# A two-layer ViT tower on one core: new orders in the second attention's pairs, and its images' means taken by VectorE from turned tokens

## The chip, the cores and the metric

The kernel runs on one core of one Trainium2 chip. The metric is the device time of one execution in microseconds: 686.94 us, the median of 3 runs (686.46 to 687.92).

## The reference, cut to what matters

128 images of 64x64 pixels become 16 patch tokens each, plus one class token: 2176 tokens of 128 numbers. Two layers follow, each an attention block and a top-2 mixture of experts (8 and 16 experts). The change lies in the second layer's attention and in the layer norms behind it:

```python
pooled = x.mean(axis=1)                      # x: normed tokens, mean over an image's 17
h1 = relu(pooled @ ps_w1.T + ps_b1); h2 = relu(h1 @ ps_w2.T + ps_b2)
logits = h2 @ ps_w3.T + ps_b3 + pattern_bias # 3 weights of an image, softmax(/0.3)
...                                          # sparse mask: the top 11 of 17 scores of a row
attn = softmax(masked); out = (attn @ v) @ proj_w.T + proj_b
h = h + attention(layernorm(h))
h = h + ffn(layernorm(h))                    # ffn itself: x + moe(norm(x)) + ff(norm(moe(...)))
```

The call `ffn(layernorm(h))` returns its own input z, the normed h, as a residual, so the output holds h + z; the router reads u, which is z normed again.

## The kernel before, in words

All engines run programs of their own and meet at semaphores; nothing plans the order, it is written by hand. Layer 2 holds the tokens as 19 tiles of 119 rows (7 images each; TT is 119). In `attention1` the tiles are handled in two ways.

**Lead-in.** Five chunks (CHUNKS: four of 4 tiles, one of 3). VectorE adds the experts' outputs of layer 1 and takes moments (L1559 to L1568), ScalarE negates the means (L1218), GpSimd makes the scale and shift (L714), ScalarE norms (L1223), TensorE turns the tiles and multiplies each with `own_mean` to get the sums of its images (L895 to L906), ScalarE copies the turned chunk out (L1233). Between them go the projections and the spread keys of pairs 0 and 1. Then `pattern`: ScalarE copies the pooled means (L1266), three small products follow on TensorE with a Relu of ScalarE between each two (L945, L1264), VectorE takes the logits (L1570) and, within pair 0, the gates (L1577). TensorE starts pair 0's scores only after `pattern`.

**Pairs.** Ten pairs (DUOS: nine of 2 tiles, one of 1), in a software pipeline that every engine walks with its own list of steps. With p the pair at the head: 
- TensorE (L1022): scores(p, 0), project(p-2), scores(p, 1), projections(p+2), turn_out(p-3), turn_probs(p-1, 0), route_products(p-3), turn_probs(p-1, 1), probs_values(p-1).
- ScalarE (L1344): norm_out(p-3), take_heads(p-2), take_projections(p+2), take_out(p-3), take_probs(p-1, 0), four spread_keys(p+2), negate_out(p-2), take_probs(p-1, 1), four spread_keys(p+2), exp(p).
- VectorE (L1673): sums(p-1), residual(p-2), sparse_keys(p), drop_keys(p), shift(p), add_normed(p-3).
- GpSimd (L764): spread_probs(p-1), which is two products L738, and norm_out(p-2), a chain of small operations.

The links between them: sums(p-1) waits for exp(p-1); spread_probs for sums; turn_probs for spread_probs (L961); take_heads for probs_values (L1298); project for take_heads (L987); residual for project (L1648); exp(p) for shift(p) (L1323); turn_out(p-3) for norm_out(p-3) and for residual(p-2) (L1001).

Then come `route(1)` on VectorE, `scatter(1)` on GpSimd (38 indirect DMAs, L792), beside it the shared expert (L1132, L1844), and the routed experts. SyncE's queue loads the second expert weights when VectorE has announced `experts_added` (L616).

Of the kernel before, what the change touches and what calls it, by code (L numbers as in the profile page):

```python
# [28 lines left out]
P = 128  # L29
D = 128  # L30
# [94 lines left out]
def vit_tower(nc, a, out):  # L125

    with ExitStack() as ctx:
# [102 lines left out]
        for name, n in (("L0_tok_b", D), ("cls_tok", D), ("L0_attn_b_proj", D), ("L0_ffn_router_b", 8),  # L230
# [28 lines left out]
        own_mean = sb("own_mean", [TT, IPT])  # L259
# [5 lines left out]
        mhalf = sb("mhalf", [P, 5])  # L265
# [20 lines left out]
        in_ve, in_rs, in_neg, in_shift, out_ve, out_rs, out_neg, out_shift, out_var, out_ve2, out_rs2, drop_gate = (  # L286
            sb(n, [TT, TILES[1]]) for n in ("in_ve", "in_rs", "in_neg", "in_shift", "out_ve", "out_rs", "out_neg",
                                            "out_shift", "out_var", "out_ve2", "out_rs2", "drop_gate"))
# [16 lines left out]
        def sem(name):  # L305
# [14 lines left out]
        in_moments, in_negated, in_rstd, in_xn, in_turned = (  # L320
            sem(n) for n in ("in_moments", "in_negated", "in_rstd", "in_xn", "in_turned"))
# [8 lines left out]
        oT_sb, v_zeroed, out_moments, out_negated, out_rstd = (  # L330
            sem(n) for n in ("oT_sb", "v_zeroed", "out_moments", "out_negated", "out_rstd"))
        z_sb, u_sb, uT_ps, uT_sb, logit1_ps = (
            sem(n) for n in ("z_sb", "u_sb", "uT_ps", "uT_sb", "logit1_ps"))
# [133 lines left out]

        def z_pair(p):
            return Rb[0:TT, 2 * (p % 2):2 * (p % 2) + 2, :]

        def z_of(p, g):
            return Rb[0:TT, 2 * (p % 2) + g, :]
# [164 lines left out]
        def _(pool):  # L637
# [12 lines left out]
            seq.mark(pool.memset(mhalf[:], -0.5))  # L650
            seq.mark(pool.memset(eps[:], EPS))
# [28 lines left out]
            seq.sync()  # L680
            seq.mark(pool.tensor_scalar(own_mean[:], own[:], 1.0 / SEQ, None, ALU.mult))
# [29 lines left out]
            def attention1():  # L711
                pool.wait_ge(rows_loaded, 16 * 8)

                def norm_in(c):  # L714

                    lo, hi = CHUNKS[c]
                    n, at = hi - lo, slice(lo, hi)
                    pool.wait_ge(in_moments, c + 1)
                    seq.step(pool.tensor_tensor(in_ve[:, at], in_mv[:, at, 1], eps[0:TT, 0:n], ALU.add))
                    seq.step(pool.tensor_tensor(in_rs[:, at], in_ve[:, at], mhalf[0:TT, 0:n], ALU.pow))  # L720
                    pool.wait_ge(in_negated, c + 1)
                    pool.tensor_tensor(in_shift[:, at], in_neg[:, at], in_rs[:, at], ALU.mult).then_inc(in_rstd, 1)
# [21 lines left out]
                def norm_out(p):  # L744
# [88 lines left out]
        def _(pe):  # L833
# [56 lines left out]
            def attention1():  # L890
# [4 lines left out]
                def turn_chunk(c):  # L895
# [4 lines left out]
                    for t in range(lo, hi):  # L900
                        pe.transpose(bank(c % 2)[:, TT * (t - lo):TT * (t - lo + 1)], xn_of[c % 2][0:TT, t - lo, :],
                                     ident[0:TT, 0:TT])
                    for t in range(lo, hi):
                        ins = pe.matmul(bank(6)[:, IPT * t:IPT * (t + 1)], xn_of[c % 2][0:TT, t - lo, :], own_mean[:],
                                        start=True, stop=True)
# [39 lines left out]
                def pattern():  # L945
                    pe.wait_ge(pooled_sb, 1)
# [995 lines left out]
```

## Time and profile before

| | |
|---|---|
| median of 3 runs | 686.94 us |
| profiled execution | 686.65 us |
| its span | 684.9 us, so 1.75 us lie around it |
| PE / DVE / ACT / POOL busy | 417.0 / 324.9 / 248.7 / 299.7 us |
| busiest line in the pairs by time of one: L738 POOL | 19 x 1840 ns |

The engine names are the profile's: PE is TensorE, PEld its weight load, DVE VectorE, ACT ScalarE, POOL GpSimd. Times in rows are microseconds from the start of the span, then the length; an x count joins neighbours of one line. A bracket says how long the engine had been idle and what ended it. PEclk is the granted TensorE clock as a share of 2.4 GHz.

### The profile page before, as it was taken

The page shows a single profiled execution, that of the slowest core. Times are in us where ns is not written, and L with a number is a line of the kernel's source. Part 1 is how long each engine was busy: PE and PEld are TensorE (multiplying, and loading weights), DVE is VectorE, ACT ScalarE, POOL GpSimd, SP SyncE. Part 2 cuts the span into 40 slices and gives each one's busy share as a digit, 9 for nine tenths or more (in the row PEclk, how much of TensorE's full clock was granted, in tenths as well). Part 3 has the DMA queues.
Part 4 walks back from the last instruction along what each step waited for, and adds up shares of the span by engine and source line. Part 5 has one row for each costly group of instructions (what it writes and reads, how often), then busy time and mean ns, then how long its engine had stood idle before and what let it go on. Part 6 is the DMA issues. An engine that isn't in the chain of part 4 may idle for free. (4 is left out here: it accounts for less than half of the span.)

```text
span 684.9 us, 11793 instructions
## 1 busy us (share of the span) xinstructions
PE 417.0 (61%) x3268; PEld 359.9 (53%) x3269; DVE 324.9 (47%) x1078; ACT 248.7 (36%) x715; POOL 299.7 (44%) x399
## 2 busy tenths in 40 slices
PE   5960800039988825747587567380019999993497
PEld 5930600028888825535466456260019888883266
DVE  1698770014443339068677763670003444441961
ACT  0050300015566615626646724230005545451242
POOL 4287427754444424214453453167743444442210
PEclk9995555559999975568887965595559999997699
DMA  8996944112111222600000000101121122212301
GB/s 325 364 180 136 263 192 122 49 48 60 58 48 56 49 77 79 245 1 1 1 1 1 2 0 1 62 25 41 41 56 43 56 58 62 62 46 67 92 17 50
DMA packets 53290, 53.75 MB, mean 78 GB/s; under 512 B 10141, under 2 KB 48837, under 8 KB 52101
## 3 DMA queue, kind: packets, MB, share of 16 engines
q1 hardware_dynamic: 46853, 42.87, 22.0%
q0 software_dynamic: 6400, 10.42, 4.9%
q8 instruction: 18, 0.29, 0.2%
q14 instruction: 19, 0.16, 0.1%
HBM read 34.53 MB, written 18.73 MB: 78 GB/s over the span
## 5 line engine op out<-in xcount | busy, mean ns | idle before, releaser
L1378 ACT ACTIVATE scratch<-M,expert_b 128x128 f32<-128x128 f32 x360 | 101.5, 371 | 129.3 <-PE M L1066 129.2
L816 POOL DMA_INDIRECT expert_out<-scratch,rows_now x90 | 86.9, 965 | 90.4 <-DVE scratch L1820 80.3
L1066 PE MATMUL M<-scratch 128*128 128x128 f32 x720 | 102.8, 288 | 10.7 <-DVE scratch L1800 8.9
L1076 PE MATMUL PS<-region,scratch 128*128 x720 | 96.8, 278 | 10.9 <-ACT scratch L1378 9.5
L1066 PEld LDWEIGHTS M<-scratch 128*128 128x128 f32 x720 | 90.2, 197 | 20.0 <-issue 7.8
L1076 PEld LDWEIGHTS PS<-region,scratch 128*128 128x128 f32 x720 | 87.6, 192 | 13.5 <-issue 13.3
L792 POOL DMA_INDIRECT expert_in<-normed,choice x72 | 74.5, 1035 | 23.0 <-issue 21.5
L1059 PE MATMUL PS<-identity,scratch 128*128 128x128 f32 x90 | 14.8, 287 | 100.7 <-DMA scratch<-expert_in 100.7
L1059 PEld LDWEIGHTS PS<-identity,scratch 128*128 128x128 f32 x90 | 11.1, 148 | 101.2 <-DMA scratch<-expert_in 54.0
L738 POOL TENSOR_TENSOR scratch<-packed_heads,own_inverse 119x952 f32<-119x952 f32 x19 | 34.6, 1840 | 55.1 <-DVE own_inverse L1643 55.1
L1800 DVE COPY scratch<-region 128x512 f32 x90 | 41.6, 465 | 34.8 <-PE M L1066 29.4
L1378 ACT ACT_TABLE_LOAD x10 | 12.8, 1283 | 73.8 <-PE M L1066 73.8
L1820 DVE TENSOR_TENSOR scratch<-PS,scratch 128x128 f32 (+1 forms) x49 | 14.3, 291 | 46.0 <-PE PS L1076 45.3
L993 PE MATMUL PS<-proj_T,scratch 128*119 128x128 f32 x76 | 16.5, 383 | 28.6 <-ACT scratch L1301 28.6
L1794 DVE TENSOR_SCALAR scratch<-PS,in_norm 128x512 f32<-128x512 f32 (+1 forms) x13 | 10.1, 778 | 48.6 <-PE PS L1059 48.1
L1820 DVE TENSOR_TENSOR scratch<-PS,region 128x128 f32 (+1 forms) x41 | 11.9, 291 | 44.2 <-PE PS L1076 44.2
L993 PEld LDWEIGHTS PS<-proj_T,scratch 128*119 128x119 f32 x76 | 13.7, 265 | 31.7 <-ACT scratch L1301 31.7
L1258 ACT ACTIVATE region<-M,head_rows 128x238 f32<-128x238 f32 (+1 forms) x80 | 29.9, 506 | 0.0
L844 PE MATMUL M<-heads,region 128*128 128x128 f32 x192 | 24.9, 298 | 7.3 <-DMA region<-in_x_dram 7.3
L1797 DVE COPY scratch<-PS 128x512 f32<-128x512 f32 (+1 forms) x11 | 7.2, 655 | 46.0 <-PE PS L1059 45.5
L844 PEld LDWEIGHTS M<-heads,region 128*128 128x128 f32 x192 | 24.4, 212 | 7.2 <-issue 4.6
L689 POOL TENSOR_TENSOR var_eps<-mean_var,eps 119x4 f32<-119x4 f32 (+5 forms) x14 | 2.8, 203 | 56.5 <-DVE mean_var L1448 29.9
(251 smaller groups left out, 827.7 us busy)
## 6 DMA issues: line engine op xcount, KB each, us to landing
region<-in_L_ffn_ew_dram SPq DMA_DIRECT2D x2, 4096.0 KB, 14.5
expert_in<-packed_heads SPq DMA_DIRECT2D x11, 516.0 KB, 11.7
scratch<-expert_in SPq DMA_DIRECT2D x22, 258.0 KB
region<-in_L_ffn_w_dram SPq DMA_DIRECT2D x2, 2048.0 KB, 23.7
region<-in_x_dram SPq DMA_DIRECT2D x2, 1920.0 KB, 16.0
region<-expert_out SPq DMA_DIRECT2D x8, 238.0 KB
scratch<-expert_out SPq DMA_DIRECT2D x8, 238.0 KB
expert_out<-scratch,rows_now POOLq DMA_INDIRECT x90, 2.2
```

Of the source, the lines that this page charges most:

```text
L738: pool.tensor_tensor(Pf[:, g].rearrange("p h (i j) -> p h i j", i=IPT), Pc[:, p % 2, g * HEADS:(g + 1) * HEADS, :].unsqueeze(2).broadcast_ ...
L792: pool.indirect_dma_start(out=xs_dram[layer], out_offset=bass.IndirectOffsetOnAxis(ap=choice[0:n, t, k:k + 1].bitcast(U32), axis=0), in_=Z ...
L816: pool.indirect_dma_start(out=ys_dram, out_offset=bass.IndirectOffsetOnAxis(ap=rows_now[:, grp % 2, g:g + 1].bitcast(U32), axis=0), in_=ys ...
L844: ins = pe.matmul(M[:, n % 4, 0:D], pixels[:, n, c, :], tokT[:, c, :], start=(c == 0), stop=(c == PIX - 1))
L993: ins = pe.matmul(bank(7)[0:TT, D * g:D * (g + 1)], oT[:, half, TT * g:TT * (g + 1)], projT[1][:, half, :], start=(half == 0), stop=(half ...
L1059: ins = pe.transpose(xsT_bank[:, g, :], xs[:, g, 0:D], ident[:])
L1066: ins = pe.matmul(M[:, slot, P * c:P * (c + 1)], w1_now[:, slot % 2, P * c:P * (c + 1)], xsT[:, slot, :], start=True, stop=True)
L1076: ins = pe.matmul(y_bank[slot], hidT[:, slot, P * c:P * (c + 1)], W2[layer][:, bass.ds(expert, 1), c, :].rearrange("p a d -> p (a d)"), st ...
L1258: ins = act.activation(k_own[:, p % 2, 0:n, :, h, :], bank(2)[:, 2 * TT:(2 + n) * TT].rearrange("p (g i j) -> p g i j", g=n, j=SEQ), ACT.C ...
L1378: ins = act.activation(hidT[:, g, P * c:P * (c + 1)], M[:, g, P * c:P * (c + 1)], (ACT.Gelu, ACT.Silu)[layer], bias=B1[layer][:, bass.ds(e ...
L1800: dve.tensor_copy(w1_now[:, slot % 2, :], W1[layer][:, bass.ds(expert, 1), :].rearrange("p a f -> p (a f)"))\
L1820: dve.tensor_tensor(ys[:, bass.ds((grp & 1) * G + g, 1), :].rearrange("p a d -> p (a d)"), y_bank[g], B2[layer][:, bass.ds(e[g], 1), :].re ...
```

## The change

It makes these edits.

- `own_mean` and its products go. VectorE sums each image's 17 turned tokens itself (`pool_images`, one tensor_reduce for a chunk), the factor 1/17 goes into the scale of the first Relu.
- The negated means are made by GpSimd (a product with `minus_one`), no longer by ScalarE, in the lead-in and in the pairs.
- TensorE issues scores(0, 0) ahead of the pattern's first product and scores(0, 1) behind it; VectorE does sparse_keys(0) ahead of pattern_logits.
- In iteration p ScalarE's take_heads(p-2) near the start becomes take_heads(p-1) near the end: behind both take_probs and the last spread_keys, ahead of exp(p). TensorE's project goes behind both scores. VectorE's residual goes behind sparse_keys.
- ScalarE makes u in one pass from R with a scale and a shift (two more small products on GpSimd); z is no longer made. R + z is computed once for all 19 tiles by VectorE, in place, ahead of experts(1).
- A new semaphore, attention_added, is raised by the addition in residual; project and turn_out wait for it.

```diff
 # GpSimd, norm_in(c)
+seq.mark(pool.tensor_tensor(in_neg[:, at], in_mv[:, at, 0], minus_one[0:TT, 0:n], ALU.mult))
 seq.step(pool.tensor_tensor(in_rs[:, at], in_ve[:, at], mhalf[0:TT, 0:n], ALU.pow))
-pool.wait_ge(in_negated, c + 1)
 # GpSimd, norm_out(p)
+seq.mark(pool.tensor_tensor(out_neg[:, at], out_mv[:, at, 0], minus_one[0:TT, 0:n], ALU.mult))
 seq.step(pool.tensor_tensor(out_ve2[:, at], out_var[:, at], out_rs[:, at], ALU.mult))
-pool.wait_ge(out_negated, p + 1)
-seq.mark(pool.tensor_tensor(out_shift[:, at], out_neg[:, at], out_rs[:, at], ALU.mult))
 seq.step(pool.tensor_tensor(out_ve2[:, at], out_ve2[:, at], eps[0:TT, 0:n], ALU.add))
-pool.tensor_tensor(out_rs2[:, at], out_ve2[:, at], mhalf[0:TT, 0:n], ALU.pow).then_inc(out_rstd, 1)
+seq.step(pool.tensor_tensor(out_rs2[:, at], out_ve2[:, at], mhalf[0:TT, 0:n], ALU.pow))
+seq.step(pool.tensor_tensor(u_scale[:, at], out_rs[:, at], out_rs2[:, at], ALU.mult))
+pool.tensor_tensor(u_shift[:, at], out_neg[:, at], u_scale[:, at], ALU.mult).then_inc(out_rstd, 1)
 # TensorE
-for t in range(lo, hi):
-    ins = pe.matmul(bank(6)[:, IPT * t:IPT * (t + 1)], xn_of[c % 2][0:TT, t - lo, :], own_mean[:], ...)
-def pattern():
-    pe.wait_ge(pooled_sb, 1)
+def pattern_and_scores():
+    pe.wait_ge(in_xnT, len(CHUNKS))
+    scores(0, 0)
+    pe.wait_ge(pooled_sb, len(CHUNKS))
     pe.matmul(bank(7)[:, 0:IPT * TILES[1]], ps1T[:], pooled, start=True, stop=True).then_inc(h1_ps, 1)
+    scores(0, 1)
 # TensorE, project(p) and turn_out(p)
+if p:
+    pe.wait_ge(attention_added, p)
-pe.wait_ge(out_moments, min(p + 2, last + 1))
+pe.wait_ge(attention_added, min(p + 2, last + 1))
 # TensorE, pairs
-    if p <= last:
+    if 0 < p <= last:
         scores(p, 0)
-    if 0 <= p - 2 <= last:
-        project(p - 2)
-    if p <= last and DUOS[p][1] > 1:
+    if 0 < p <= last and DUOS[p][1] > 1:
         scores(p, 1)
     if p == 0:
         gates()
+    if 0 <= p - 2 <= last:
+        project(p - 2)
 # ScalarE
-def negate_in(c): ...
-def negate_out(p): ...
-act.activation(pooled, bank(6)[:, 0:IPT * TILES[1]], ACT.Copy).then_inc(pooled_sb, 1)
-act.activation(h1T, bank(7)[...], ACT.Relu, bias=cols[:, 0:1]).then_inc(h1_sb, 1)
+act.activation(h1T, bank(7)[...], ACT.Relu, bias=cols[:, 0:1], scale=1.0 / SEQ).then_inc(h1_sb, 1)
 # ScalarE, norm_out(p)
-if p >= 2:
-    act.wait_ge(logits_ready, 1 + tiles_through(p - 2))
-...  (z by Identity with out_shift and out_rs, then Z by Copy with out_rs2)
+for t in range(t0, t0 + n):
+    act.activation(Z[0:TT, t, :], R[0:TT, t, :], ACT.Identity,
+                   bias=u_shift[:, t:t + 1], scale=u_scale[:, t:t + 1]).then_inc(u_sb, 1)
 # ScalarE, pairs
-    if 0 <= p - 2 <= last:
-        take_heads(p - 2)
...
     if p + 2 <= last:
         spread_keys(p + 2, HEADS // 2, HEADS)
+    if 0 <= p - 1 <= last:
+        take_heads(p - 1)
     if p <= last:
         exp(p)
 # VectorE
-seq.step(dve.tensor_tensor(R[...], bank(7)[...], R[...], ALU.add))
+dve.tensor_tensor(R[...], bank(7)[...], R[...], ALU.add).then_inc(attention_added, 1)
+dve.wait_ge(attention_added, p + 1)
-seq.mark(dve.tensor_tensor(R[0:TT, t0:t0 + n, :], R[0:TT, t0:t0 + n, :], z_pair(p)[:, 0:n, :], ALU.add))
+def pool_images(c):
+    lo, hi = CHUNKS[c]
+    dve.wait_ge(in_xnT, c + 1)
+    dve.tensor_reduce(pooled[:, IPT * lo:IPT * hi], turned_all[:, TT * lo:TT * hi].rearrange("p (i j) -> p i j", j=SEQ),
+                      AX.X, ALU.add).then_inc(pooled_sb, 1)
 for c in range(len(CHUNKS)):
     add_experts(c)
+    if c >= 2:
+        pool_images(c - 2)
 seq.sync()
 announce(experts_added)
+pool_images(len(CHUNKS) - 2)
+pool_images(len(CHUNKS) - 1)
+sparse_keys(0)
 pattern_logits()
 # VectorE, pairs
         sums(p - 1)
+    if 0 < p <= last:
+        sparse_keys(p)
     if 0 <= p - 2 <= last:
         residual(p - 2)
-    if p <= last:
-        sparse_keys(p)
...
-        add_normed(p - 3)
+        take_logits(p - 3)
 # VectorE, ahead of experts(1)
+def add_normed():
+    seq.mark(dve.tensor_scalar(z_scale[:], out_rs[:], 1.0, None, ALU.add))
+    seq.step(dve.tensor_tensor(z_shift[:], out_neg[:], out_rs[:], ALU.mult))
+    for t in range(TILES[1]):
+        seq.mark(dve.tensor_scalar(tile(R, t, TT), tile(R, t, TT), z_scale[:, t:t + 1], z_shift[:, t:t + 1],
+                                   ALU.mult, ALU.add))
+    seq.sync()
+add_normed()
 experts(1)
```

## Rows read from the trace of the kernel before

**Rows 1.** Stretches: from:to, length, PE, PEld, DVE, ACT, POOL busy, PEclk, DMA, GB/s

```profile
344.00:357.00 13.00, 9.71 (x124) 7.74 (x118) 10.00 (x42) 7.91 (x22) 6.02 (x10) 0.89 0.01 2
...
409.00:422.00 13.00, 9.27 (x67) 8.38 (x68) 8.07 (x36) 5.08 (x13) 6.09 (x11) 0.50 0.01 3
```

**Rows 2.** Waits, 300 to 418 us: total, times, longest (us)

```profile
PE PS L993 <- ACT scratch L1301: 26.4, 9, 5.2
```

**Rows 3.** Timeline of VectorE, pairs 2 to 8: first and last shift, one residual

```profile
326.00 0.44 DVE L1632 TENSOR_TENSOR packed_heads<-packed_heads,row_max 119x272 f32<-119x272 f32 x1
...
395.82 0.42 DVE L1650 TENSOR_TENSOR residual<-PS,residual 119x256 f32<-119x256 f32 x1 [2.82 <-PE PS L993]
...
396.80 0.25 DVE L1656 BATCH_NORM_AGGREGATE out_mv<-out_stats 119x2 f32<-119x6 f32 x2
...
404.17 0.44 DVE L1632 TENSOR_TENSOR packed_heads<-packed_heads,row_max 119x272 f32<-119x272 f32 x1
```

**Rows 4.** Timeline of pair 1 on VectorE, with GpSimd's two products

```profile
304.86 0.43 DVE L1452 TENSOR_REDUCE row_sum<-packed_heads 119x16 f32<-119x272 f32 x1 [4.63 <-ACT packed_heads L1326]
...
305.97 3.81 POOL L738 TENSOR_TENSOR scratch<-packed_heads,own_inverse 119x952 f32<-119x952 f32 x2 [22.70 <-DVE own_inverse L1643]
306.28 1.82 DVE L1602 TENSOR_TENSOR scratch<-scratch,minus_sparse 119x272 f32<-119x272 f32 x1
...
308.13 1.34 DVE L1607 MAX8 scratch<-scratch 119x8 f32<-119x17 f32 x16
...
314.13 0.44 DVE L1632 TENSOR_TENSOR packed_heads<-packed_heads,row_max 119x272 f32<-119x272 f32 x1
...
315.06 0.44 DVE L1452 TENSOR_REDUCE row_sum<-packed_heads 119x16 f32<-119x272 f32 x1 [0.49 <-ACT packed_heads L1326]
```

**Rows 5.** Timeline of TensorE and ScalarE in pair 6

```profile
373.69 0.37 PE L1003 MATMUL PS<-identity,normed 119*128 119x119 f32 x2
...
373.90 0.99 PE L966 MATMUL PS<-identity,scratch 119*119 119x119 f32 x8
...
374.42 0.56 ACT L1308 ACTIVATE heads<-PS,in_norm 128x238 f32<-128x238 f32 x1
...
379.47 0.54 ACT L1326 ACTIVATE packed_heads<-packed_heads 119x272 f32<-119x272 f32 x1
...
381.14 0.66 ACT L1301 ACTIVATE scratch<-PS 128x476 f32<-128x476 f32 x1
```

**Rows 6.** Timeline of the lead-in's end

```profile
278.72 1.73 PE L904 MATMUL PS<-own_mean,residual_bias 119*128 119x7 f32 x8
...
284.60 0.28 ACT L1266 ACTIVATE scratch<-PS 128x133 f32<-128x133 f32 x1
...
287.88 2.94 PE L938 MATMUL M<-region 128*32 128x136 f32 x40
287.99 0.16 DVE L1572 TENSOR_TENSOR pattern_logits<-PS,pattern_b 128x3 f32<-128x3 f32 x1 [14.64 <-PE PS L951]
...
291.84 1.34 DVE L1607 MAX8 scratch<-scratch 119x8 f32<-119x17 f32 x16
```

**Rows 7.** Timeline of the pairs' tail, from the last exponential on

```profile
415.53 0.31 ACT L1326 ACTIVATE packed_heads<-packed_heads 119x136 f32<-119x136 f32 x1
...
416.73 1.83 POOL L738 TENSOR_TENSOR scratch<-packed_heads,own_inverse 119x952 f32<-119x952 f32 x1 [2.00 <-DVE own_inverse L1643]
...
421.59 1.81 PE L966 MATMUL PS<-identity,scratch 119*119 119x119 f32 x8
...
426.76 0.35 ACT L1301 ACTIVATE scratch<-PS 128x238 f32<-128x238 f32 x1
...
434.45 0.17 DVE L1665 TENSOR_TENSOR logits<-M,bias_rows 119x16 f32<-119x16 f32 x1 [1.35 <-PE M L1013]
```

**Rows 8.** Two lines: VectorE's scaling of a tile, GpSimd's output DMAs (durations in ns)

```profile
L1468 DVE TENSOR_SCALAR normed<-residual,mean_var,rstd x34: 316/343/1036, 22.4 to 82.2; 128x128 f32<-128x128 f32 x34
...
L816 POOL DMA_INDIRECT expert_out<-scratch,rows_now x90: 952/958/1037, 155.8 to 624.8; - x90
```

More of the change, by code:

```diff
@@ L329, in vit_tower @@
             sem(n) for n in ("spread", "pT_ps", "pT_sb", "oT_ps", "own_inverted"))
[L330 to L333, printed above, removed]
+        oT_sb, v_zeroed, attention_added, out_moments, out_rstd = (
+            sem(n) for n in ("oT_sb", "v_zeroed", "attention_added", "out_moments", "out_rstd"))
+        u_sb, uT_ps, uT_sb, logit1_ps = (
+            sem(n) for n in ("u_sb", "uT_ps", "uT_sb", "logit1_ps"))
         shared_up, shared_hid, shared_y = (
@@ L680, in _ @@
             seq.sync()
-            seq.mark(pool.tensor_scalar(own_mean[:], own[:], 1.0 / SEQ, None, ALU.mult))
-            seq.sync()
             pool.memset(carrier[:], 0.0).then_inc(consts, 1)
@@ L900, in turn_chunk @@
                     for t in range(lo, hi):
-                        pe.transpose(bank(c % 2)[:, TT * (t - lo):TT * (t - lo + 1)], xn_of[c % 2][0:TT, t - lo, :],
-                                     ident[0:TT, 0:TT])
-                    for t in range(lo, hi):
-                        ins = pe.matmul(bank(6)[:, IPT * t:IPT * (t + 1)], xn_of[c % 2][0:TT, t - lo, :], own_mean[:],
-                                        start=True, stop=True)
+                        ins = pe.transpose(bank(c % 2)[:, TT * (t - lo):TT * (t - lo + 1)], xn_of[c % 2][0:TT, t - lo, :],
+                                           ident[0:TT, 0:TT])
                     ins.then_inc(in_turned, 1)
@@ L1216, in attention1 @@
                 act.wait_ge(l1_loaded, 16 * 15)
-                def negate_in(c):
-                    lo, hi = CHUNKS[c]
-                    act.wait_ge(in_moments, c + 1)
-                    act.activation(in_neg[:, lo:hi], in_mv[:, lo:hi, 0], ACT.Copy, scale=-1.0).then_inc(in_negated, 1)
                 def norm_in(c):
@@ L1264, in pattern @@
                 def pattern():
-                    act.wait_ge(in_turned, len(CHUNKS))
-                    act.activation(pooled, bank(6)[:, 0:IPT * TILES[1]], ACT.Copy).then_inc(pooled_sb, 1)
                     act.wait_ge(h1_ps, 1)
-                    act.activation(h1T, bank(7)[:, 0:IPT * TILES[1]], ACT.Relu, bias=cols[:, 0:1]).then_inc(h1_sb, 1)
+                    act.activation(h1T, bank(7)[:, 0:IPT * TILES[1]], ACT.Relu, bias=cols[:, 0:1],
+                                   scale=1.0 / SEQ).then_inc(h1_sb, 1)
                     act.wait_ge(h2_ps, 1)
@@ L1356, in attention1 @@
                         spread_keys(p + 2, 0, HEADS // 2)
-                    if 0 <= p - 2 <= last:
-                        negate_out(p - 2)
                     if 0 <= p - 1 <= last and DUOS[p - 1][1] > 1:
@@ L1649, in residual @@
                     dve.wait_ge(in_bias, (t0 + n - 1) // G + 1)
-                    seq.step(dve.tensor_tensor(R[0:TT, t0:t0 + n, :], bank(7)[0:TT, 0:n * D]
-                                               .rearrange("p (g d) -> p g d", g=n), R[0:TT, t0:t0 + n, :], ALU.add))
+                    dve.tensor_tensor(R[0:TT, t0:t0 + n, :], bank(7)[0:TT, 0:n * D].rearrange("p (g d) -> p g d", g=n),
+                                      R[0:TT, t0:t0 + n, :], ALU.add).then_inc(attention_added, 1)
+                    dve.wait_ge(attention_added, p + 1)
                     for t in range(t0, t0 + n):
```

37 lines of the change are left out of this document (9 added, 28 removed).

## The prediction

> **What bounds the kernel now.** I read the page's 40 slices first (VectorE busiest in the pairs, TensorE nowhere full there), then the stretches of the pairs, the waits, the timelines. Nothing is full: in 13 us of full pairs PE is busy 9.71 us, DVE 10.00, ACT 7.91, POOL 6.02 [rows 1]. So a chain bounds them, and the waits name it: TensorE's project waits for ScalarE's take_heads 26.4 us in 9 times [rows 2], and VectorE's residual, which stands ahead of sparse_keys in VectorE's list, waits for project, 2.82 us in pair 8 [rows 3]. The ring is shift, exp, norm_out, take_heads, project, residual, sparse_keys, drop, shift. From the shift of pair 2 (326.00) to that of pair 8 (404.17) six pairs take 78.17 us, 13.03 us each [rows 3]. In the lead-in VectorE sits 14.64 us idle before the pattern's logits [rows 6]: ScalarE and TensorE bound it.
>
> **The pairs, step by step.** Take_heads and project now run during the pair before, so the ring becomes VectorE's own work. I add it up from pair 1, which had no residual and no wait. From the sums (304.86) to the first MAX8 (308.13) 3.27; from there to the last instruction of shift (314.13) 6.00; from that to the next sums (315.06), with the exponential between, 0.93 [rows 4]. Together 10.20. The residual adds 396.80 - 395.82 + 0.17 (the next instruction starts 0.17 into the last one, my estimate) = 1.15 [rows 3]. The period is 11.35 us.
>
> In the 3.27 lies a price that the change makes permanent. L1602 has two inputs in SBUF and took 1.82 us in pair 1, where it met GpSimd's L738 (305.97, two products in 3.81); operations of its size take 0.44 (L1632) [rows 4]. Today most pairs escape, since VectorE waits for project while L738 runs. In the new order L1602 comes right behind sums in every pair, as in pair 1, so I charge 1.38 us a pair, seven times. By the Trainium skill's page "SBUF — State Buffer", section "Who interferes with whom", a VectorE instruction with two SBUF inputs and a GpSimd one that reads SBUF exclude each other for a whole instruction, whichever comes first; the 1.82 agrees. Without that the period is 9.97, the lower bound.
>
> Is ScalarE ready by then? Counted from the sums, the addition in residual ends 3.27 + 0.42 = 3.7, so turn_out starts at about 3.8, 0.2 before the first turn_probs. In pair 6 turn_out's start (373.69) is 5.78 before exp (379.47), less about 0.1 for the negation that goes [rows 5]. Take_heads adds 0.66 [rows 5]: exp could start at 10.1. VectorE allows it at 3.27 + 1.15 + 6.00 + 0.48 = 10.9. So VectorE bounds, with 0.8 us to spare while TensorE's clock is high. Project and both scores fit: the heads are there before exp, and residual needs project only 3.3 later. GpSimd has 3.81 + about 3.5 of small operations (two products and a negation more, 0.2 to 0.3 each) in 11.35.
>
> Sum for the pairs:
> - pair 0 to 1: nothing, there is no residual in it and exp(0) still waits for projections(2) and their spread keys, which follow the gates;
> - pair 1 to 2: 326.00 - 314.13 = 11.87 [rows 3, 4] becomes 11.35: -0.5;
> - pairs 3 to 8: 6 x (13.03 - 11.35): -10.1;
> - pair 8 to 9 (one tile): exp(9) came 415.53 - 404.65 = 10.9 after exp(8) (404.17 + 0.48) [rows 3, 7]. VectorE could now do it in some 8.9, but take_heads(8) stands before exp(9) and needs two rounds of turned probs; at the low clock (0.50 here [rows 1]) that is about 11, at the high one about 9. I take 10.5: -0.4, between -2.0 and 0.
> - tail: from exp(9) to the last logits 18.92 (415.53 to 434.45) [rows 7]. The last spread was done at 416.73 + 1.83 = 418.56, but its turning began at 421.59, behind project(8) and residual(8) [rows 7]. These are out of the way now. So the turning starts at 3.2 instead of 6.06, and the heads, which then no longer stand behind norm_out(8), come at about 6.9 (3.2 + 1.81 + two copies, values) instead of 11.23 (426.76) [rows 7]: -4.3. Two more GpSimd steps (+0.5) and one activation instead of two (-0.45) on the last chain; I round for joints: -4.1, between -2 and -5.
>
> **The lead-in.** After each chunk's turns TensorE loses the own_mean products, 1.73 us for four tiles [rows 6], for which ScalarE waited. I followed the chunks: chunks 0 and 1 give 1.9 together (GpSimd's negation costs 0.27 in each, and the statistics of VectorE hold chunk 2), chunk 3 1.6, chunk 4 1.0: -4.5 at the last copy. At least the last two chunks' 3.0 are saved, at most 4 x 1.73 + 1.3 = 8.2. From the end of that copy (284.60) to MAX8 of pair 0 (291.84) are 7.24 now: pooled copy 0.28, pattern until 287.99, scores 2.94, two operations, MAX8 [rows 6]. Then: scores(0, 0) 1.47, the pattern's 3.39 - 0.33, scores(0, 1) in it at 1.47 less a Relu hidden under it 0.4, then pattern_logits 0.55: 6.15. -1.1, of which I take 1.0, so -5.5 in all (-2.5 to -8). The reduces cost VectorE about 0.65 for a chunk of 476 elements (0.43 for 272 [rows 4], proportional 0.75): two stand ahead of the last moments, 1.3 us, while those wait for ScalarE anyway; the last lies beside scores(0, 0). Uncovered it would be 0.6. The load of the second weights starts some 2 us later and has over 200 us to land.
>
> **R + z at one go** takes 19 operations of L1468's kind, 0.34 each, 6.5 us [rows 8], while GpSimd issues the 38 scatter DMAs that bound that stage; VectorE is idle there. The output DMAs of GpSimd ran beside 90 fp32 copies of VectorE and took 0.952 to 1.037 [rows 8]: at most 0.09 lost in one. I charge 0.5; the ends are 0 and 6.5. The Trainium skill speaks against this step: "SBUF — State Buffer", section "SBUF: two separate sides", says that while VectorE runs an fp32 operation of this kind from SBUF to SBUF, which takes both its ports, GpSimd cannot write the descriptors of its DMAs. By it the 6.5 would all be on the path.
>
> **Sum:** -5.5 - 0.5 - 10.1 - 0.4 - 4.1 + 0.5 = -20.1. The profiled execution's 686.65 becomes 666.55; the median lies 0.29 above it: 666.8 us.
>
> **Rivals.**
> - A, L1602 is free: L738 starts too late to catch it, or gives way. Against it: it was caught in pair 1, which had no wait between sums and it [rows 4]. 7 x 1.38 less: 657.1. Chance 0.06.
> - B, ScalarE's way decides: TensorE stays at the low clock in the turns. Turning eight heads takes 1.81 instead of 0.99 [rows 5, 7], turn_out 0.68 instead of 0.37 by the same ratio. ScalarE is then ready at 10.1 + 0.31 + 2 x 0.82 = 12.05 instead of 10.9; period 12.5, seven times 1.15 more: 674.9. For it: clock 0.50 in the last pairs [rows 1]. Against: 0.89 in full ones, and less idle time now. Chance 0.20.
> - C, slower: TensorE is throttled through all pairs and becomes the bound. At full speed a pair is 9.71 x 0.89 = 8.6 us of work [rows 1]; by the ratio 1.81/0.99 it is 15.8 at the low level. 7 x (15.8 - 11.35) = 31: 698. It decides from a period of 11.35 + 20.1/7 = 14.2, a granted clock of about 0.61. Against: the clock rose where TensorE was fed. Chance 0.04.
> - D, the 19 operations hold the scatter up: +6.0: 672.8. Chance 0.07.
> - E, the lead-in gives nothing since another engine takes over its pace: 672.3. Chance 0.05.
>
> My forecast has 0.58. The range takes in A and B with a little of the lead-in's and tail's bounds: 657 to 676. About 0.2%, 1.4 us, is what a measurement of this kernel can tell from no change. Faster: all but C and a mix of B, D and E, 0.94; same 0.01; slower 0.05.
>
> **What would show it.** Period of L1632 11.3 to 11.4 in pairs 3 to 8; L1602 at 1.8 in each; no wait of L993 for L1301 in them; L1601 and L1650 without idle time before them; first MAX8 near 286.3; 15 us from the last L1326 to the logits; L792 at 1.08 beside the 19 operations. A period under 10.5 means A, gaps before L1326 with ScalarE busy mean B, a scatter over 56 us D. A stage outside that moves by over 2 us would make the sum wrong whatever the total.

## The result and the profile after

The changed kernel takes 663.14 us, the median of 4 runs (662.29 to 663.92), against 687.09 us for the one before in the same session. The ratio is 0.965, with a 95% interval of 0.9632 to 0.9669. The forecast was 666.8 us, in a range of 657 to 676. The profiled execution took 662.54 us, with a span of 660.5 us: 24.1 us less than 686.65, where the sum had 20.1. Lines have moved: L738 is now L730, L1602 is L1578, L1632 is L1608, L1650 is L1626, L993 is L991, L1301 is L1280.

The same stretches of the pairs as in [rows 1] (from:to, length, busy time of each engine, PEclk, DMA share, GB/s), and one of them in steps of about one pair:

```profile
344.00:357.00 13.00, 10.48 (x113) 9.71 (x112) 11.98 (x41) 7.66 (x19) 8.88 (x12) 0.74 0.01 3
309.00:320.00 11.00, 8.87 (x117) 7.46 (x116) 10.02 (x38) 6.33 (x17) 7.47 (x11) 1.00 0.01 1
320.00:331.00 11.00, 7.30 (x69) 6.84 (x71) 10.02 (x38) 7.00 (x18) 7.47 (x11) 0.64 0.01 2
```

VectorE, the third busy time, is at work 11.98 of 13 us where it had 10.00: it is the bound now. (In a pair of 11.18 us it is busy 10.20, and 1.38 of that is L1578 standing, as shown below.) GpSimd went from 6.02 to 8.88. TensorE's clock is granted at its full level, 2.4 GHz, in one pair, and is down at 1.2 GHz for most of the next, without the period changing. The waits from 300 to 400 us (total, times, longest) show who has slack:

```profile
PE PS L1001 <- DVE residual L1626: 16.6, 6, 3.7
...
DVE row_sum L1428 <- ACT packed_heads L1305: 6.2, 9, 2.7
...
PE PS L991 <- ACT scratch L1280: 0.8, 1, 0.8
DVE scratch L1577 <- PE M L928: 0.6, 1, 0.6
```

The wait of project (L991) for take_heads (L1280), 26.4 us in [rows 2], is down to 0.8 us, once, behind the last exponential. TensorE waits for VectorE. VectorE itself waits for the exponential, most often 0.5 us, and once for scores (L928). One pair on VectorE, with GpSimd's products, answers to [rows 3, 4]:

```profile
319.80 0.44 DVE L1608 TENSOR_TENSOR packed_heads<-packed_heads,row_max 119x272 f32<-119x272 f32 x1
...
320.74 0.43 DVE L1428 TENSOR_REDUCE row_sum<-packed_heads 119x16 f32<-119x272 f32 x1 [0.50 <-ACT packed_heads L1305]
...
321.68 0.43 DVE L1577 TENSOR_TENSOR scratch<-M,minus_sparse 119x272 f32<-119x272 f32 x1
321.84 3.81 POOL L730 TENSOR_TENSOR scratch<-packed_heads,own_inverse 119x952 f32<-119x952 f32 x2 [3.15 <-DVE own_inverse L1619]
322.15 1.82 DVE L1578 TENSOR_TENSOR scratch<-scratch,minus_sparse 119x272 f32<-119x272 f32 x1
324.00 0.42 DVE L1626 TENSOR_TENSOR residual<-PS,residual 119x256 f32<-119x256 f32 x1
...
330.98 0.44 DVE L1608 TENSOR_TENSOR packed_heads<-packed_heads,row_max 119x272 f32<-119x272 f32 x1
```

From L1608 to L1608 are 11.18 us. The addition L1578, work of 0.44 us, takes 1.82: it starts 0.3 us behind the first of GpSimd's two products (3.81 together) and ends at 323.97, about when that first one is done. That happens in every full pair but one (there 1.11, since VectorE had first waited for scores). Over six pairs, from shift(2) at 319.80 to shift(8) at 387.08, the period is 11.21 us.

Lead-in, end of the pairs and scatter:

```profile
279.73 0.47 ACT L1229 ACTIVATE heads<-M 128x357 f32<-128x357 f32 x1 [0.95 <-PE M L894]
...
285.87 0.16 DVE L1548 TENSOR_TENSOR pattern_logits<-PS,pattern_b 128x3 f32<-128x3 f32 x1 [0.80 <-PE PS L946]
...
286.34 0.79 DVE L1583 MAX8 scratch<-scratch 119x8 f32<-119x17 f32 x9
...
398.24 0.57 ACT L1280 ACTIVATE scratch<-PS 128x476 f32<-128x476 f32 x1 [1.28 <-PE PS L977]
398.70 0.31 ACT L1305 ACTIVATE packed_heads<-packed_heads 119x136 f32<-119x136 f32 x1
...
413.17 0.17 DVE L1639 TENSOR_TENSOR logits<-M,bias_rows 119x16 f32<-119x16 f32 x1 [3.06 <-PE M L1011]
...
443.69 1.07 POOL L785 DMA_INDIRECT expert_in<-normed,choice  x1 [0.30 <-issue]
...
444.06 5.17 DVE L1839 TENSOR_SCALAR residual<-residual,z_scale,z_shift 119x128 f32<-119x128 f32 x19
445.07 1.07 POOL L785 DMA_INDIRECT expert_in<-normed,choice  x1 [0.30 <-issue]
```

and of the kernel before, the copy of the last chunk:

```profile
284.24 0.47 ACT L1236 ACTIVATE heads<-M 128x357 f32<-128x357 f32 x1 [2.04 <-PE PS L904]
```

The last turned chunk is out at 280.20 and the first MAX8 is at 286.34 (before: 284.71 and 291.84). The 19 scalings lie in 5.17 us beside scatter DMAs that keep their 1.07 us and their pitch of 1.38. By milestones of the two profiled executions, in us:

| stretch | before | after | measured | predicted |
|---|---|---|---|---|
| start to first MAX8 | 291.84 | 286.34 | -5.5 | -5.5 |
| first MAX8 to shift(1) | 22.29 | 22.28 | 0.0 | 0 |
| shift(1) to shift(2) | 11.87 | 11.18 | -0.7 | -0.5 |
| shift(2) to shift(8) | 78.17 | 67.28 | -10.9 | -10.1 |
| shift(8) to exp(9) | 11.36 | 11.62 | +0.3 | -0.4 |
| exp(9) to last logits | 18.92 | 14.47 | -4.4 | -4.1 |
| last logits to last scatter DMA | 69.90 | 69.72 | -0.2 | +0.5 |
| last scatter DMA to last output DMA | 120.45 | 117.69 | -2.8 | 0 |

One stretch stands out that the change does not touch: the second stage of experts.

### The profile page after: what moved, and what is told of

Its sections match the earlier page's. It is cut to its first block, busy times and chain, and to the rows that moved or that the text cites. A ratio compares the mean times of both kernels' runs of the same rounds, so it can differ in the third digit from the quotient of the medians.

```text
span 660.5 us, 11701 instructions
## 1 busy us (share of the span) xinstructions
PE 412.0 (62%) x3230; PEld 357.6 (54%) x3231; DVE 335.1 (51%) x1094; ACT 243.2 (37%) x680; POOL 311.1 (47%) x424
## 4 chain that ended last, share of the span: by engine, by line
PE 40%; DVE 21%; POOL 15%; issue 10%; DMA 6%; ACT 5%; DVEq 2%; SPq 0%; ACTq 0%; POOLq 0%
PE M L1064 11%; POOL expert_in L785 11%; PE PS L1074 10%; PE PS L1168 3%; DVE scratch L1578 2%; PE M L1158 2%; DMA region<-in_x_dram 2%; POOL region L453 2%; PE M L837 2%; PE PS L961 2%; PE M L862 2%; DVE scratch L1583 1%; PE PS L1057 1%; ACT scratch L1354 1%; PE M L928 1%
## 5 line engine op out<-in xcount | busy, mean ns | idle before, releaser
L1074 PE MATMUL PS<-region,scratch 128*128 x720 | 98.6, 281 | 10.7 <-ACT scratch L1354 9.3
L1074 PEld LDWEIGHTS PS<-region,scratch 128*128 128x128 f32 x720 | 89.1, 195 | 13.4 <-issue 13.2
L730 POOL TENSOR_TENSOR scratch<-packed_heads,own_inverse 119x952 f32<-119x952 f32 x19 | 36.0, 1916 | 52.9 <-DVE own_inverse L1619 52.9
L961 PE MATMUL PS<-identity,scratch 119*119 119x119 f32 x152 | 29.8, 363 | 3.1 <-POOL scratch L730 3.0
L1783 DVE COPY scratch<-PS 128x512 f32<-128x512 f32 (+1 forms) x11 | 7.2, 656 | 46.1 <-PE PS L1057 45.6
L961 PEld LDWEIGHTS PS<-identity,scratch 119*119 119x119 f32 x152 | 26.5, 267 | 4.3 <-POOL scratch L730 4.3
L837 PEld LDWEIGHTS M<-heads,region 128*128 128x128 f32 x192 | 23.0, 200 | 8.1 <-issue 5.8
```

The lines of the kernel that those rows point to most:

```text
L730: pool.tensor_tensor(Pf[:, g].rearrange("p h (i j) -> p h i j", i=IPT), Pc[:, p % 2, g * HEADS:(g + 1) * HEADS, :].unsqueeze(2).broadcast_ ...
L837: ins = pe.matmul(M[:, n % 4, 0:D], pixels[:, n, c, :], tokT[:, c, :], start=(c == 0), stop=(c == PIX - 1))
L961: ins = pe.transpose(bank(4 + half)[0:TT, TT * h:TT * (h + 1)], Pf[:, g, 4 * half + h, :], ident[0:TT, 0:TT])
L1074: ins = pe.matmul(y_bank[slot], hidT[:, slot, P * c:P * (c + 1)], W2[layer][:, bass.ds(expert, 1), c, :].rearrange("p a d -> p (a d)"), st ...
```

## The experiments

The profiles of runs of the same code differ by up to 4 us ahead of the lead-in (the last output DMA of the first stage of experts starts between 246.5 and 250.6 us). So periods and stretches are compared below, and times only by their medians. "Kernel before" in each session ran beside them and had 687.6 to 688.7 us.

### The lead-in alone, and the orders taken back

`lead_only` is the kernel before with the lead-in's edits. `orders_undone` is the changed kernel with

```diff
+project(p - 2)          # TensorE, between scores(p, 0) and scores(p, 1)
-project(p - 2)          # behind both
+take_heads(p - 2)       # ScalarE, ahead of take_projections(p + 2)
-take_heads(p - 1)       # ahead of exp(p)
+residual(p - 2)         # VectorE, ahead of sparse_keys(p)
-residual(p - 2)         # behind it
```

> The kernel before with the lead-in's edits alone (means of the images by VectorE from the turned tokens, pair 0's scores between the pattern's products and its keys ahead of the pairs, the negation on GpSimd); the orders in the pairs stay the old ones. My theory: the first MAX8 comes 5.5 to 6.4 us earlier, the period of the pairs stays 13.0 us, and all that follows moves up by the same, so 681 us (680.3 to 682). Rival: the 2.76 us that the second stage of experts lost in the changed kernel belong to the lead-in's edits, then 678.3. Rival: the lead-in's gain is used up in the old pairs, whose exp of pair 1 was late for another reason, then 686.

Measured: 676.17 us (675.01 to 679.84), ratio 0.9843 (0.9818 to 0.9867). The period is 12.97 us, as before. From the last output DMA of the first stage of experts to the first MAX8 it is 38.7 us instead of 45.3: -6.6, a little over the first theory. (This stretch varies in one and the same code too: 44.0 to 45.6 us in the four profiles without the lead-in's edits, 37.4 to 39.4 in the ten with them.) The median lies 4.8 us under the expected 681; 3.5 of them are the second stage of experts, 116.9 us instead of 120.45. So the rival was right that this gain comes with the lead-in's edits, though its 678.3 was still 2 us above the median.

> The changed kernel with the three old orders of the pairs put back: TensorE projects pair p-2 ahead of the scores of pair p again, ScalarE takes the heads at the top of the turn again, and VectorE's residual stands ahead of the keys again. My theory: the orders alone make the period, so it goes back from 11.21 to 13.0 us, shift(8) less shift(2) to 78.2 us, and the time to 681 us (679.5 to 683), that is 18 us over the changed kernel, with the second stage of experts free to take 117.7 or 120.5 us. Rival: part of the shorter period came from the new split of work in the lead-in (the pairs start in another phase), then the period is 12 to 12.5 us and the time 672 to 676.

Measured: 674.90 us (672.04 to 676.56), ratio 0.9819 (0.9793 to 0.9844), period 13.00. The orders make the whole of the shorter period: 674.90 - 663.14 = 11.8 us, from two sessions, of which 6 x 1.79 = 10.7 lie in the six pairs, while the new split of the layer norms gives the period nothing.

At the end of the pairs it is the other way round. The last full shift and the last logits of `orders_undone`:

```profile
401.50 0.44 DVE L1608 TENSOR_TENSOR packed_heads<-packed_heads,row_max 119x272 f32<-119x272 f32 x1
...
427.57 0.17 DVE L1639 TENSOR_TENSOR logits<-M,bias_rows 119x16 f32<-119x16 f32 x1 [3.06 <-PE M L1011]
```

That is 26.07 us with the old orders, and 26.09 (11.62 + 14.47) in the changed kernel, against 30.28 in the kernel before and in `lead_only`. (Three more profiles of the kernel before and its two variants, below, have 28.8, 30.3 and 30.3.) So these 4.2 us come with what is left of the change, the new split of the layer norms and the earlier release of turn_out, and the three orders together add nothing to them: they bring the way from the last exponential down from 15.98 to 14.47, and that exponential itself 1.53 us later. Which part of the split does it was not tried.

The expected 681 was too high by what did not come back: these 4.2 us, and the shorter stage of experts, here 117.4.

### Each order by itself

Each of `heads_undone` and `residual_first` takes back one of the three pairs of lines above; `heads_alone`, `project_alone` and `residual_alone` take back two.

> The changed kernel with one of its three orders put back: ScalarE takes the heads at the top of the turn, ahead of exp's two halves, as before. My theory: the projection of a pair is then ready a turn earlier or later by what ScalarE's queue gives, it is not in VectorE's loop of product, add, keys and MAX8, and the period goes up by less than 1 us: 11.2 to 12.2, the time 663 to 669, taken as 666. Rival: ScalarE's place of the heads is the one that closed the old loop (heads, projection, scores, exp), then the period is back at 13.0 us and the time 674 to 681.

> The changed kernel with VectorE's residual put back ahead of the next pair's keys, the other two orders new. My theory: VectorE is the bound of the pairs (10.0 to 10.1 of 11 us busy), its work is the same in either order and the second product of GpSimd still blocks the add for 1.8 us, so the period stays at 11.2 (11.0 to 11.6) and the time at 663 (662 to 665.5). Rival: the residual then waits for the projection that TensorE now makes late, and VectorE stands: the period 12.5 to 13.0, the time 671 to 674. Second rival: TensorE, which waited 16.6 us in 6 waits for the residual, has it 2.8 us earlier, its clock stays up and the period falls to 10.6, the time to 659.5.

> Of the three new orders only ScalarE's: the heads are taken at the end of the turn before, TensorE's project stands between the two scores and VectorE's residual ahead of the keys, as before; everything else as in the changed kernel. My theory: the old ring (shift, exp, heads, project, residual, keys, shift) opens at any one of its links, and the heads, taken early, open it by themselves; the residual ahead of the keys then fills the time in which GpSimd's product locks the add, so the period is 10.2 us as with the residual first, and the time 655 (653.5 to 657). Rival: project between the scores waits for the values' last products or holds up the scores, and VectorE waits for scores: period 10.8 to 11.5, 659 to 664. Second rival: all of the gain hangs on project's place, then the period is 13.0 and the time 675 to 678.

> Of the three new orders only TensorE's: project(p-2) behind both scores of pair p; ScalarE takes the heads at the top of the turn and VectorE's residual stands ahead of the keys, as before. My theory: the ring stays closed, since heads, project, residual and keys still follow exp one behind the other, and project now comes later still; the period is 13.0 to 14.0 us and the time 675 to 683. Rival: it was project's wait, which held up the scores behind it, that cost the time; then VectorE has its scores early and the period falls to 10.2 to 11.2, the time to 655 to 663.

> Of the three new orders only VectorE's: the residual behind the next pair's keys; ScalarE takes the heads at the top of the turn and TensorE's project(p-2) stands between the two scores, as before. My theory: the residual no longer stands between project and the keys, but project, which waits for the heads, still stands ahead of the second half of the scores, which the keys need: the ring stays closed through the scores, with 0.9 us of scores more in it and 1.2 us of residual less, so the period is 12.3 to 13.2 us and the time 670 to 677. Rival: the residual's place alone opens the ring, then the period is 11.2 us, with the add locked for 1.8 us in every pair, and the time 663.

| kernel | heads early | project late | residual late | period | median us | ratio to before (95%) |
|---|---|---|---|---|---|---|
| orders_undone | | | | 13.00 | 674.90 | 0.9819 (0.9793 to 0.9844) |
| residual_alone | | | x | 13.49 | 681.65 | 0.9887 (0.9850 to 0.9924) |
| project_alone | | x | | 11.91 | 669.11 | 0.9716 (0.9692 to 0.9741) |
| heads_undone | | x | x | 11.20 | 663.60 | 0.9674 (0.9648 to 0.9700) |
| changed kernel | x | x | x | 11.21 | 663.14 | 0.9650 (0.9632 to 0.9669) |
| residual_first | x | x | | 10.50 | 654.96 | 0.9531 (0.9508 to 0.9555) |
| heads_alone | x | | | 10.23 | 654.98 | 0.9505 (0.9481 to 0.9530) |

The table says more than the theories did. The heads taken early open the ring by themselves: with the two other orders old, the period is 10.23 us and the kernel is 8 us faster than the changed one. The two other orders together open it as well (`heads_undone`, 11.20, where the theory of less than 1 us more held), so in the changed kernel the early heads add nothing; but this way costs 1 us a pair. The residual behind the keys, in contrast, is a loss once the heads are early: 10.23 becomes 11.2. `residual_first` has 10.23 in six of its seven pairs from 1 to 8, and 11.85 in the one left. The eighth mixture, heads early and residual late with project between the scores, was not run.

Three expectations missed. I took `residual_first` for no change; its second rival gave the right direction with a wrong reason (TensorE fed earlier). For `project_alone` I expected a closed ring of 13 to 14 us. The ring is closed, but with both scores ahead of the wait for the heads only the residual still waits (VectorE, one residual; TensorE and ScalarE around it):

```profile
347.19 0.54 ACT L1280 ACTIVATE scratch<-PS 128x476 f32<-128x476 f32 x1
...
347.79 1.13 PE L991 MATMUL PS<-proj_T,scratch 128*119 128x128 f32 x8 [3.29 <-ACT scratch L1280]
348.96 0.42 DVE L1626 TENSOR_TENSOR residual<-PS,residual 119x256 f32<-119x256 f32 x1 [1.38 <-PE PS L991]
```

That is 10.23 + 1.38 and 0.3 more on L1578 (1.02), close to the 11.86 of its usual pairs. In `residual_alone` the projection still stands between the scores and waits, and the scores wait behind it; now the keys wait for those, instead of the residual for the projection, and wait longer:

```profile
340.28 1.94 PE L991 MATMUL PS<-proj_T,scratch 128*119 128x128 f32 x8 [3.16 <-ACT scratch L1280]
...
342.15 1.58 PE L928 MATMUL M<-region 128*32 128x136 f32 x20
...
343.80 0.44 DVE L1577 TENSOR_TENSOR scratch<-M,minus_sparse 119x272 f32<-119x272 f32 x1 [3.73 <-PE M L928]
```

### Why the residual's place costs 0.95 us

The pair of `heads_alone`, VectorE and the two products:

```profile
345.84 0.27 DVE L1619 TENSOR_TENSOR own_inverse<-inverse,own_image 119x112 f32<-119x112 f32 x1
346.03 0.42 DVE L1626 TENSOR_TENSOR residual<-PS,residual 119x256 f32<-119x256 f32 x1
346.19 3.81 POOL L730 TENSOR_TENSOR scratch<-packed_heads,own_inverse 119x952 f32<-119x952 f32 x2 [2.11 <-DVE own_inverse L1619]
...
347.17 0.41 DVE L1577 TENSOR_TENSOR scratch<-M,minus_sparse 119x272 f32<-119x272 f32 x1
347.61 0.71 DVE L1578 TENSOR_TENSOR scratch<-scratch,minus_sparse 119x272 f32<-119x272 f32 x1
347.98 2.03 POOL L730 TENSOR_TENSOR scratch<-packed_heads,own_inverse 119x952 f32<-119x952 f32 x1
348.35 1.34 DVE L1583 MAX8 scratch<-scratch 119x8 f32<-119x17 f32 x16
349.73 0.58 DVE L1586 TENSOR_TENSOR scratch<-scratch 119x272 f32<-119x272 f32 x1
```

The residual, the statistics and L1577 each have one tensor in PSUM or one input only, and run beside the product at their normal lengths. They fill 1.4 us of its first half. L1578, with both inputs in SBUF, comes when that half is nearly over, and gets in between the two products after 0.71. (The row at 347.98 is the second product by itself; the first alone takes 1.83.) In the changed kernel it comes first and stands idle 1.38 us, with the unhindered work queued behind it. The guess is a lock: the two operations exclude each other, and one stands while the other runs. To tell it from a product that slows whatever VectorE does in SBUF, one input was moved to PSUM:

```diff
+bias = bank(p % 2)[0:TT, 272:280]
+if p < 2:
+    seq.mark(dve.tensor_copy(bias, minus_sparse[0:TT, 1, :]))
 seq.step(dve.tensor_tensor(g4(drop_key[:, 0:N]), g4(scores_of(p)), by_head(0), ALU.mult))
-seq.step(dve.tensor_tensor(g4(drop_key[:, 0:N]), g4(drop_key[:, 0:N]), by_head(1), ALU.add))
+seq.step(dve.tensor_tensor(g4(drop_key[:, 0:N]), g4(drop_key[:, 0:N]), bias..., ALU.add))   # bias broadcast as by_head
```

> The changed kernel with its own orders (keys ahead of the residual); only the addition's second input, one number per head, lies in free columns of PSUM instead of SBUF. The instructions and the arithmetic are the same, but for one small copy in each of pairs 0 and 1. My theory: the 1.8 us of the addition are a lock between it and GpSimd's product, for two inputs in SBUF alone; with one it takes 0.44 to 0.5 us, the period falls from 11.18 to 10.2 to 10.4 us, and the time by 5 to 7 us to 656 to 658. Rival: whatever VectorE does in SBUF is held up by the product, and the addition still takes 1.1 us or more; then the period stays at 10.9 to 11.2 and the time at 661 to 663.

Measured: 655.29 us (654.28 to 655.36), ratio 0.9515 (0.9485 to 0.9545), period 10.07, both a little under what was expected. Here the addition is L1581:

```profile
333.01 0.44 DVE L1581 TENSOR_TENSOR scratch<-scratch,M 119x272 f32<-119x272 f32 x1
333.48 0.42 DVE L1630 TENSOR_TENSOR residual<-PS,residual 119x256 f32<-119x256 f32 x1
...
334.62 1.31 DVE L1587 MAX8 scratch<-scratch 119x8 f32<-119x17 f32 x16
335.97 0.65 DVE L1590 TENSOR_TENSOR scratch<-scratch 119x272 f32<-119x272 f32 x1
```

Same place, same size, same data: 0.44 instead of 1.82. The next operation with two SBUF inputs, L1590, meets the end of the second product and takes 0.65. The addition still reads one input in SBUF and writes there, so the rival is out: the lock is shown, and it depends on where the inputs lie. "Who interferes with whom" in the Trainium skill's page "SBUF — State Buffer" states it for two SBUF inputs against a GpSimd operation that reads SBUF; the 1.82 and 0.44 agree.

The period of 10.03 in nearly every pair is also what the prediction gave for a free addition, 9.97.

### A mixed order

`heads_alone` loses 1.6 us in pair 1 to 2, `residual_first` in pair 7 to 8 and again ahead of exp(9). `hybrid` tries to have neither:

```diff
 # TensorE; the rest as in residual_first
     if 0 < p <= last:
         scores(p, 0)
+    if 1 <= p - 2 <= last:
+        project(p - 2)
     if 0 < p <= last and DUOS[p][1] > 1:
         scores(p, 1)
...
-    if 0 <= p - 2 <= last:
-        project(p - 2)
+    if p == 2:
+        project(0)
```

> The heads taken early and the residual ahead of the keys, with project between the two scores except for the very first one, project(0), which stands behind both scores of pair 2. My theory: with project between the scores, pair 1 to 2 took 11.86 us, since project(0) waits for the first turned probabilities; behind the scores it took 10.23, but there pair 7 to 8 took 11.86 in a stretch of low TensorE clock and exp(9) came 10.1 us after exp(8) instead of 8.4. The mixed order should have 10.23 us in every pair from 2 to 8 and 8.4 at the end, so 1.6 us less than either: 653.4 us (652.5 to 655). Rival: the stretch of low clock comes in this order too and takes the 1.6 us back: 655. Either way the interval may not separate them.

Measured: 654.95 us (653.02 to 656.77), ratio 0.9517 (0.9484 to 0.9549). The expected 653.4 missed: the 1.6 us only moved, to pair 2 to 3 (11.87). The rows show how in the one late pair of `heads_alone`, from 1 to 2:

```profile
313.86 3.62 POOL L730 TENSOR_TENSOR scratch<-packed_heads,own_inverse 119x952 f32<-119x952 f32 x2 [6.39 <-DVE own_inverse L1619]
314.15 0.42 DVE L1626 TENSOR_TENSOR residual<-PS,residual 119x256 f32<-119x256 f32 x1 [0.37 <-PE PS L991]
...
315.30 0.41 DVE L1577 TENSOR_TENSOR scratch<-M,minus_sparse 119x272 f32<-119x272 f32 x1
315.74 2.04 DVE L1578 TENSOR_TENSOR scratch<-scratch,minus_sparse 119x272 f32<-119x272 f32 x1
```

The residual waits 0.37 us for its projection. With that L1578 misses the gap between the two products and stands through the whole of the second: 2.04 instead of 0.71. A delay of a third of a microsecond makes the pair 11.86 us instead of 10.23. In `hybrid` the residual waits 0.31 us in pair 2 to 3, and its addition takes 2.10. The rival had named the source, a stretch of low clock; `hybrid` ahead of that residual:

```profile
318.00:324.00 6.00, 6.00 (x70) 5.06 (x68) 4.99 (x13) 4.87 (x12) 3.42 (x9) 0.55 0.00 0
```

TensorE is busy all the time there, at a granted clock of 0.55. In `heads_alone` it is the same from 311.00 to 314.20 (0.61): the scores ahead of project take 1.58 us, where those of the next pair take 0.87. So the late projection comes from a slow TensorE with no idle time. In `residual_first` it is the same at pair 8, where TensorE had been at the low level from 365 to 370 us (granted 0.50) and the residual came 0.79 us late: L1578 takes 1.62. The four kernels at 655 us (`residual_first`, `heads_alone`, `hybrid`, `bias_psum`) can't be told apart; all beat both given kernels.

### The second stage of experts

In it four tiles take 9.05 us in the kernel before and 8.65 us in the changed one and all other kernels with the lead-in's edits, though the stage's code is the same.

> The kernel before, unchanged, once more, for the second stage of experts: from the last scatter DMA to the last output DMA it took 120.45 us in the first profile of before and 116.94 to 117.75 us in the changed kernel and four of its relatives, while the first stage took 106.06 us there and 107.6 to 108.3 us in them. Theory: those are phases that an execution falls into, independent of the edits, so this profile gives 117 to 118 us for the second stage, or 120.4 again if the phase is fixed by the instruction order. Rival: the 120.45 belong to the old code ahead of the stage and come back within 0.2 us, and the first stage at 106.1 us.

> The kernel before with one unused tile of 20 bytes a partition allocated where the changed kernel has minus_one, and nothing else: every later tile lies 20 bytes (or a rounded step) further in SBUF. The second stage of experts took 9.05 us for four tiles in both profiles of the kernel before, and 8.65 us in all six profiles of kernels with the lead-in's edits, though its code is the same. Theory: it is the place of the tiles, then this one gives 8.65 us and 117.4 us for the stage. Rival: it is a phase set by the moments at which the stage is entered; then this one gives 9.05 us and 120.5 to 121.2 us.

> The kernel before with two copies of 0.43 us, from and to a tile that nothing uses there, on VectorE behind the first four tiles of the second stage of experts. In that stage the kernels with 9.05 us for four tiles have their one blocked copy (0.61 to 0.66 us) at the third place of the loop, where TensorE waits for it; those with 8.65 us have it at the first place, or not at all, where it is hidden. Theory: two rhythms of one loop, and the moments of the first tiles decide which one it falls into; 0.9 us of delay at the second four tiles, which start 0.4 to 0.7 us later in the faster kernels, send it into the fast one: 8.65 us, 117 to 118.5 us for the stage. Rival: the rhythm does not come from those moments; then it stays at 9.05 and 120.5 to 122 us.

The kernel before once more: 688.03 us, the stage 121.17 us, four tiles in 9.05; the first stage of experts took 107.8 us, not 106.1, so that 106.1 was a single execution's. With the tile of 20 bytes: 686.0 us, 120.94, 9.05, so it is not this shift of the tiles' places. With two idle copies:

```diff
+if layer and is_zero(grp):
+    for k in range(2):
+        dve.tensor_copy(heads[:, 512 * k:512 * (k + 1)], heads[:, 1024 + 512 * k:1536 + 512 * k])
```

685.41 us, the stage 117.12 us, four tiles in 8.63: with 0.9 us of added work the stage is 3.3 to 4.1 us shorter. Each of these three is a single execution, so the stretches are the evidence and not the times. One turn of the loop in the kernel before:

```profile
560.81 0.96 POOL L816 DMA_INDIRECT expert_out<-scratch,rows_now  x1 [1.18 <-DVE scratch L1820]
...
561.34 0.66 DVE L1800 COPY scratch<-region 128x512 f32 x1 [1.28 <-PE M L1066]
...
562.05 1.16 PE L1066 MATMUL M<-scratch 128*128 128x128 f32 x8 [0.59 <-DVE scratch L1800]
```

and in `before_kicked`:

```profile
561.88 0.96 POOL L816 DMA_INDIRECT expert_out<-scratch,rows_now  x1 [1.20 <-DVE scratch L1820]
562.20 0.43 DVE L1800 COPY scratch<-region 128x512 f32 x1 [1.07 <-PE M L1066]
562.68 1.16 PE L1066 MATMUL M<-scratch 128*128 128x128 f32 x8
...
565.01 0.97 POOL L816 DMA_INDIRECT expert_out<-scratch,rows_now  x1 [0.56 <-POOL rows_now L805]
...
565.62 0.60 DVE L1800 COPY scratch<-region 128x512 f32 x1
...
567.06 1.15 PE L1066 MATMUL M<-scratch 128*128 128x128 f32 x8
```

One copy of weights in each turn takes 0.59 to 0.66 instead of 0.43, beside an output DMA's issue on GpSimd. Both such copies shown start 0.5 to 0.6 us into the issue; one that starts 0.32 us into it (562.20) keeps its 0.43. What in the issue holds the copy is not shown. In the slow rhythm TensorE waits 0.59 us for that very copy; in the fast one the held copy is two places further in the loop, where its result is needed only 0.8 us later. (The expectation counts the copies from the stage's first, two of which lie ahead of the loop's.) That the loop has two rhythms is shown, by 9.05 in three profiles and 8.63 with the two added copies. That the moments of the entry decide is the likeliest reading, not proven: it rests on one execution, and the copies also add instructions to the loop's code. All ten kernels with the lead-in's edits fall into the fast one; which of the edits does it was not tried and stays open.

## Why the prediction was right, and where it was not

- **The ring, and VectorE as the next bound**: right. The period is 11.21 us for 11.35. The parts were 10.20 for pair 1's way and 1.15 for the residual; the second of them is 1.15 still (324.00 to 325.15), the first is 10.03 (11.18 - 1.15): the 6.00 us from MAX8 to shift became 5.83 (325.15 to 330.98).
- **L1602 at 1.82 in every pair**: right in place and price. The reason given for its escape before was not the whole one. I wrote that most pairs escape because VectorE waits for project while the product runs; in `heads_alone`, from pair 2 on, VectorE does not wait for project, and L1578 still takes only 0.71, because the residual stands ahead of it. From that I should have seen that the residual's new place is what makes the price permanent: an edit of the three costs 0.95 us a pair.
- **"Take_heads and project now run during the pair before, so the ring becomes VectorE's own work"**: true of the whole, but I gave the credit to all orders together. Heads alone do it (10.23), project late alone gives 1.1 of the 2.8 us, the residual late alone loses 0.5; without the heads it takes both others (11.20).
- **ScalarE ready in time**: right for the pairs, where VectorE waits some 0.5 us for the exponential, and once 0.62 us for scores. The last pair missed: exp(9) came 11.14 us after exp(8), not 10.5, since take_heads(8) stood ahead of it and waited 1.28 us for TensorE at the low level (the prediction had "about 11" for that case, and took a value between). That is the rival B in one place; elsewhere in the changed kernel the pairs with a granted clock of 0.65 to 0.74 have periods of 11.17 and 11.18, the same as the one at 1.00.
- **Tail**: -4.4 for -4.1, and the way is as forecast: the last turning starts 3.08 us behind exp(9) (3.2), the heads' last copy 6.76 (6.9). The cause given is not borne out. The prediction credits project(8), residual(8) and the heads moved out of the way; but `orders_undone`, where they stand as before, reaches the last logits as soon after shift(8) (26.07 us and 26.09). In the prediction's terms, nearly nothing was put down to the new split of the layer norms here, and the 4.2 us came without the orders. That the sum of both terms, -4.5, fits so well is in part luck.
- **Lead-in**: -5.5 for -5.5. The last chunk's copy ended 4.5 us earlier (4.5 in the sum) and 6.14 us followed it (6.15). Part of this agreement is luck, since the stage ahead of it ended 0.75 us later in this execution; counted from that stage's last output DMA the gain is 6.3, and 6.6 in `lead_only`.
- **R + z at one go**: charged 0.5, measured nothing: the scatter DMAs at 1.07 us and a pitch of 1.38 beside 19 operations in 5.17 us. The Trainium skill's page "SBUF — State Buffer", section "SBUF: two separate sides", had warned of this step. The trace has the operations going at 0.27 us each with the DMAs at their usual length; so the 6.5 us of that rule did not appear. Whether these short operations took both ports with the descriptors written in between, or did not take them, no run here tells; nor what many more of them would cost. Beside the output DMAs of the last stage some of VectorE's copies take 0.2 us longer; if anyone gave way there, it was VectorE.
- **Missed**: the second stage of experts, -2.8 us, the largest error in the sum. It was in no term, since the change has no instruction there. The prediction had named this as a sign that would make the sum wrong whatever the total: a stage outside that moves by over 2 us. With it the sum would have been 663.8, against the 662.5 of the profiled execution.

Rivals A, C, D and E did not come about.

## What to carry to other kernels

When several orders are changed at once, time each alone and in pairs: here one of three gives all of the period's gain and one takes a third of it back. Compare the ends of a pipeline as well as its period: here they gained by another edit. An operation with both inputs in SBUF is best put behind work with PSUM or single inputs while GpSimd runs a long product from SBUF, or gets one of its inputs in PSUM. A period that hangs on a slot between two locked operations can jump by 1.6 us for 0.4 us of lateness, so look at the lengths of each such operation pair by pair, not at their mean.

## What was not expected of the hardware

- A lock of 1.38 us on an operation of 0.44 us vanished when an operand of 8 numbers per partition, read by broadcast, moved from SBUF to PSUM.
- The same loop ran at 9.05 or at 8.65 us for four tiles through a whole stage, in the same code; with 0.9 us of work added at its entry the stage was 3.3 to 4.1 us shorter (120.45, 121.17 and 120.94 against 117.12).
- The first stage of experts took 106.1 us in one profile and 107.6 to 108.5 in all others, whatever the kernel; that stays open.
